# Residual x tiles asked for by GpSimd, a reordered prologue, an earlier bias load and later triangles in a transformer layer

### What does this kernel compute?

```python
x = x + _L0_attn_ref(_layernorm(x), Wq, Wk, Wv, Wo)   # rope, window of 512, softmax
x = x + _L0_ffn_ref(_layernorm(x), W0, bias0, W1, bias1)
# _L0_ffn_ref: D = gelu(X @ W0.T + bias0) in f16; E = D @ W1.T + bias1 in f16
```

### What was edited?

The residual's x tiles are asked for on GpSimd's queue, between its loads of attention output, under the same waits as before. In the prologue k weights are asked for after x tile 2 has landed, v weights after x tile 7; tiles 3, 7 and 11 are loaded and normalized in halves; the keys of statistics, norm, transpose and copies are set apart from each other; where ScalarE has a norm and a copy out of PSUM in one slot, the copy now comes first, and a Ln on a constant precedes everything; a few matmuls whose result nobody reads follow transposes 2, 3 and 6; a block's first k item waits for the second copies only at its third slot. The first bias tile of the second FFN product is asked for at unit 40 instead of 62. The triangle masks of most groups come four slots later, and with them the product with v. New semaphores (left out of the diff) count the halves.

```diff
 T_KEY = [k + 4 for k in S_KEY]
-G_KEY = [T_KEY[4 * g + 3] + (8 if 56 <= g < 58 else 14) for g in range(NGRP)]
+G_KEY = [T_KEY[4 * g + 3] + (8 if 56 <= g < 58 else 18) for g in range(NGRP)]
...

-TR_KEY = [-20, -15, -10, -5, 5, 8, 11, 14,
-          25, 29, 33, 37, 42, 46, 50, 54, 58, 62, 66, 70]
+TR_KEY = [-20, -15, -10, -5, 7, 8, 8, 10,
+          28, 32, 35, 38, 43, 48, 53, 57, 62, 67, 72, 78]
+TA_KEY = [k + 2 for k in TR_KEY]
+TD_KEY = [k + 2 for k in TR_KEY]
+ST_KEY = [k - 5 for k in TR_KEY]
+LN_KEY = [k - 3 for k in TR_KEY]
+LN_KEY[4:8] = [3, 5, 6, 7]
+TA_KEY[0:8] = [-17, -12, -7, -2, 6, 7, 8, 11]
+ST_KEY[4:8] = [0, 1, 3, 4]
+TD_KEY[4:8] = [2, 5, 6, 7]
+HALVED = (3, 7, 11)
+WARM = {2: 8, 3: 3, 6: 6}
...
 T_TR = table(enumerate(TR_KEY))
-T_TE = table((t, k + 2) for t, k in enumerate(TR_KEY))
-T_ST = table((t, k - 5) for t, k in enumerate(TR_KEY))
-T_NM = table((t, k - 4) for t, k in enumerate(TR_KEY))
-T_LN = table((t, k - 3) for t, k in enumerate(TR_KEY))
+T_TA = table(enumerate(TA_KEY))
+T_TD = table(enumerate(TD_KEY))
+T_ST = table(enumerate(ST_KEY))
+T_LN = table(enumerate(LN_KEY))
 T_YA = table((w, 4 * (NPROJ + w) + 4) for w in range(NWO))
 T_YS = table((w, 4 * (NPROJ + w) + 5) for w in range(NWO))
 T_NM2 = table((t, wq(t) + (22 if t < 15 else 18)) for t in range(16))
 T_LN2 = table((t, wq(t) + (23 if t < 15 else 19)) for t in range(16))
 T_YST = table((t, wq(t) + 20) for t in range(14))
 T_LST = table((t, wq(t) + (27 if t < 15 else 20)) for t in range(16))
-T_XL = table((t, max(wq(t) - 28, 0 if t == 0 else 4 * NPROJ + 1))
-             for t in range(16))
...
         def pe_transpose(tn, t, r):
-            if r == 0:
+            if t in HALVED and r == 0:
+                tn.wait_ge(fs["sLh"], HALVED.index(t) + 1)
+            else:
                 tn.wait_ge(fs["sLn"], t + 1)
-                if t == 0:
+                if t == 0 and r == 0:
...
                     tn.wait_ge(fs["sTe0"], 4 * b + 4)
-                    tn.wait_ge(fs["sTe1"], 4 * b + 4)
+            if u == 0 and kind == "k" and half == 0 and q == 2:
+                tn.wait_ge(fs["sTe1"], 4 * b + 4)
...
                 sc.wait_ge(fs["sTr"], 2 * t - 2)
-            sc.activation(lnb[t % 2][:], xb[XB[t]][:], AF.Identity,
-                          scale=rstd[:, t % 2:t % 2 + 1],
-                          bias=nmr[:, t % 2:t % 2 + 1]).then_inc(fs["sLn"], 1)
+            j = t % 2
+            if t in HALVED:
+                sc.activation(lnb[j][:, 0:1024], xb[XB[t]][:, 0:1024],
+                              AF.Identity, scale=rstd[:, j:j + 1],
+                              bias=nmr[:, j:j + 1]).then_inc(fs["sLh"], 1)
+                sc.activation(lnb[j][:, 1024:D], xb[XB[t]][:, 1024:D],
+                              AF.Identity, scale=rstd[:, j:j + 1],
+                              bias=nmr[:, j:j + 1]).then_inc(fs["sLn"], 1)
+            else:
+                sc.activation(lnb[j][:], xb[XB[t]][:], AF.Identity,
+                              scale=rstd[:, j:j + 1],
+                              bias=nmr[:, j:j + 1]).then_inc(fs["sLn"], 1)
...
             ins.then_inc(fs["sOpen"], 1)
+
+        def pe_warm(tn, n):
+            for _ in range(n):
+                tn.matmul(pv_bank, idh[:],
+                          idh[:, :].unsqueeze(1).broadcast_to([128, 4, 128]),
+                          start=True, stop=True)
...

-        def sp_xload(s, t):
+        def pool_xload(s, t):
...
                 s.dma_start(idh[:], idh_in).then_inc(fs["sCst"], 16)
-                for t in range(4):
+                for t in range(3):
                     s.dma_start(xb[t][:], x_ctx[t * 128:(t + 1) * 128, :]
                                 ).then_inc(sX[t], 16)
-                s.wait_ge(sX[2], 16)
+                s.dma_start(xb[3][:, 0:1024], x_ctx[384:512, 0:1024]
+                            ).then_inc(fs["sXh"], 16)
+                s.dma_start(xb[3][:, 1024:D], x_ctx[384:512, 1024:D]
+                            ).then_inc(sX[3], 16)
+                s.wait_ge(sXp[2], 16)
...
                 s.dma_start(bias0_s[:], bias0_t).then_inc(fs["sB0"], 16)
-                s.wait_ge(sXp[3], 16)
+                s.wait_ge(sXp[0], 32)
...
                         sp_ostore(s, g)
-                    for t in T_XL.get(q, ()):
-                        sp_xload(s, t)
...
                         sp_ystore(s, 13 + u // 3)
+                    if u == 40:
+                        s.wait_ge(sYs[3], 64)
+                        load_b1(s, 0)
...
                         load_a(s, 2)
-                        s.wait_ge(fs["sGst0"], 16 * 32)
-                        load_b1(s, 0)
...
                 def load_x(t):
+                    r0 = t * 128
                     g.wait_ge(fs["sLn"], XB_PREV[t] + 1)
-                    g.dma_start(xb[XB[t]][:], x_ctx[t * 128:(t + 1) * 128, :]
-                                ).then_inc(sXp[XB[t]], 16)
-
+                    if t in HALVED:
+                        g.dma_start(xb[XB[t]][:, 0:1024],
+                                    x_ctx[r0:r0 + 128, 0:1024]
+                                    ).then_inc(fs["sXhp"], 16)
+                        g.dma_start(xb[XB[t]][:, 1024:D],
+                                    x_ctx[r0:r0 + 128, 1024:D]
+                                    ).then_inc(sXp[XB[t]], 16)
+                    else:
+                        g.dma_start(xb[XB[t]][:], x_ctx[r0:r0 + 128, :]
+                                    ).then_inc(sXp[XB[t]], 16)
+
+                g.wait_ge(sX[2], 16)
                 load_w(0, "k", sWK)
-                g.wait_ge(sX[2], 16)
-                load_w(0, "v", sWV)
                 for t in range(4, NT0):
                     load_x(t)
                     if t == 7:
+                        load_w(0, "v", sWV)
...
                 pool_oload(g, 1, 0)
+                pool_xload(g, 0)
...
                         pool_oload(g, 1, 1)
-                for b in range(2, 5):
+                pool_oload(g, 2, 0)
+                for t in range(1, 4):
+                    pool_xload(g, t)
+                pool_oload(g, 2, 1)
+                for b, t0, t1 in ((3, 4, 7), (4, 7, 11)):
+                    for t in range(t0, t1):
+                        pool_xload(g, t)
                     pool_oload(g, b, 0)
                     pool_oload(g, b, 1)
+                for t in range(11, 16):
+                    pool_xload(g, t)
...
                         pe_transpose(tn, t, 1)
+                        if t in WARM:
+                            pe_warm(tn, WARM[t])
...
                 sc.wait_ge(fs["sEps"], 1)
+                sc.activation(sm[:, 13:14], eps_t, AF.Ln)
                 for q in range(Q0, Q1):
+                    for t in T_TA.get(q, ()):
+                        act_tevac(sc, t)
                     for t in T_LN.get(q, ()):
                         act_norm(sc, t)
-                    for t in T_TE.get(q, ()):
-                        act_tevac(sc, t)
...
                 for q in range(Q0, Q1):
-                    for t in T_TE.get(q, ()):
+                    for t in T_TD.get(q, ()):
                         dve_tevac(v, t)
                     for t in T_ST.get(q, ()):
-                        if t < 4:
-                            v.wait_ge(sX[t], 16)
-                        else:
-                            v.wait_ge(sXp[XB[t]], 16 * XB_USE[t])
                         for k in range(4):
+                            if t in HALVED and k == 0:
+                                v.wait_ge(fs["sXh" if t < 4 else "sXhp"],
+                                          16 * max(HALVED.index(t), 1))
+                            elif k == (2 if t in HALVED else 0):
+                                if t < 4:
+                                    v.wait_ge(sX[t], 16)
+                                else:
+                                    v.wait_ge(sXp[XB[t]], 16 * XB_USE[t])
                             dve_stats(v, t, k, xb[XB[t]][:, k * 512:(k + 1) * 512])
-                    for t in T_NM.get(q, ()):
```

More of the change, by code:

```diff
@@ L285, in build_nc @@
         fs = {n: ctx.enter_context(nc.semaphore(n)) for n in (
-            "sCst", "sOpen", "sSeed", "sRec", "sEps", "sTab", "sTab2", "sMsk", "sBn", "sAg", "sRs", "sNm", "sLn", "sTr",
+            "sCst", "sOpen", "sSeed", "sRec", "sEps", "sTab", "sTab2", "sMsk", "sBn", "sAg", "sRs", "sNm", "sLn", "sLh", "sXh", "sXhp", "sTr",
             "sTe0", "sTe1", "sItem", "sEv", "sRm", "sRope", "sS", "sPc",
```

### What does the profiler show before the change?

The page is one execution under the profiler, slowest core; times in us unless marked ns, Lnnn a source line. Parts: engine busy times, 40 slices in busy tenths (PEclk is TensorE's granted clock), DMA queues, the critical chain, the costliest instruction groups (busy, mean ns, idle before and its releaser), DMA issues.

```text
span 2786.9 us, 44308 instructions; the slowest of 8 cores (2764.4 to 2786.9 us)
## 1 busy us (share of the span) xinstructions
PE 2724.8 (98%) x14786; PEld 1407.1 (50%) x14786; DVE 1561.6 (56%) x2989; ACT 1015.1 (36%) x1822; POOL 194.2 (7%) x348
## 2 busy tenths in 40 slices
PE   5899999999999999899999999999999999999999
PEld 3566666666666654344444444444444444444444
DVE  5755655555555564355555655555555556655455
ACT  5856656566565652122222222222211111111111
POOL 1010000000000000000000000101000000010000
PEclk9999999999999999999999999999999999999999
DMA  9464444344445789788777666787468677977665
GB/s 248 140 101 79 79 75 78 68 72 77 77 76 102 135 236 205 207 217 189 164 155 155 150 139 139 155 165 161 127 175 225 171 173 181 253 175 198 166 171 178
DMA packets 291710, 420.66 MB, mean 151 GB/s; under 512 B 183840, under 2 KB 224800, under 8 KB 279200
## 3 DMA queue, kind: packets, MB, share of 16 engines
q0 software_dynamic: 51328, 176.18, 34.8%
q1 hardware_dynamic: 235648, 224.86, 29.4%
q10 hardware_dynamic: 4512, 16.78, 1.9%
HBM read 417.75 MB, written 92.27 MB: 183 GB/s over the span
## 4 chain that ended last, share of the span: by engine, by line
PE 88%; DMA 6%; DVE 2%; SPq 1%; issue 1%; ACT 1%; DVEq 0%; POOL 0%; ACTq 0%; POOLq 0%
PE pk L822 27%; PE pk L866 23%; PE pk L361 15%; PE pk L353 9%; PE ptr L866 4%; PE pk L385 3%; DMA l_sp<-lnb 2%; PE pk L441 2%; SPq L706 1%; DMA xb<-x_ctx 1%; PE pk L406 1%; DMA y_sp<-yb 1%; PE pk L409 1%; DMA pt<-pb 1%; PE pk L413 1%
## 5 line engine op out<-in xcount | busy, mean ns | idle before, releaser
L822 PE MATMUL pk<-xop,w0r 128*128 128x512 f16 x2048 | 473.5, 379 | 1.0 <-ACT ts L1237 1.0
L866 PE MATMUL pk<-w1s,aq 128*128 128x512 f16 x2048 | 466.4, 379 | 0.0
L822 PE MATMUL pk<-xop,w0s 128*128 128x512 f16 x1536 | 362.8, 379 | 0.0
L866 PEld LDWEIGHTS pk<-w1s,aq 128*128 128x128 f16 x2048 | 200.7, 98 | 242.4 <-issue 1.4
L822 PEld LDWEIGHTS pk<-xop,w0r 128*128 128x128 f16 x2048 | 200.3, 98 | 242.8 <-issue 1.4
L534 ACT ACTIVATE pb<-pk,sm 128x512 f16<-128x512 f32 x256 | 175.9, 687 | 200.7 <-DVE sm L616 199.9
L866 PE MATMUL pk<-w1s,as 128*128 128x512 f16 x1024 | 245.5, 380 | 3.2 <-DVE as L955 3.2
L822 PEld LDWEIGHTS pk<-xop,w0s 128*128 128x128 f16 x1536 | 150.3, 98 | 181.2
L385 PE MATMUL pk<-wo,oT 128*128 128x512 f16 x1024 | 228.1, 383 | 10.9 <-DVE yb L644 10.9
L513 ACT ACTIVATE pb<-pb,sm 128x512 f16<-128x512 f16 x256 | 185.0, 723 | 93.1 <-DVE sm L622 92.8
L616 DVE TENSOR_REDUCE sm<-pk 128x1 f32<-128x512 f32 x256 | 177.1, 692 | 27.4 <-DVE pk L611 1.4
(11 more groups left out here) (100 smaller groups left out, 3378.4 us busy)
## 6 DMA issues: line engine op xcount, KB each, us to landing
w0r<-w_l POOLq DMA_DIRECT2D x128, 512.0 KB, 7.1
aq<-g_sp SPq DMA_DIRECT2D x40, 1280.0 KB, 6.7
g_sp<-gst SPq DMA_DIRECT2D x64, 640.0 KB, 3.9
w1s<-w_l POOLq DMA_DIRECT2D x64, 512.0 KB, 10.1
aq<-g_sp SPq DMA_DIRECT2D x32, 960.0 KB, 6.7
xb<-x_ctx POOLq DMA_DIRECT2D x16, 1024.0 KB, 9.8
yb<-x_ctx SPq DMA_DIRECT2D x16, 1024.0 KB, 7.8
y_sp<-yb SPq DMA_DIRECT2D x16, 1024.0 KB, 10.0
```

The costliest lines, as they stand in the source:

```text
L822: ins = tn.matmul(bank(u, which), lhs[:, k, :], xblk(tp, rhs_blk)[:, k * 512:(k + 1) * 512], start=(first and k == 0), stop=(k == 7), skip ...
L866: ins = tn.matmul(f2_bank(u, which), alhs(u, lblk, k), w1blk(p0 + k, bblk), start=(first and k == 0), stop=(last and k == nk - 1), skip_gr ...
```

### How long did it take before?

| what | value |
|---|---|
| timed runs, median (lowest to highest) | 2801.42 us (2798.08 to 2843.92) |
| profiled execution, time | 2788.44 us |
| its span, slowest core (all cores) | 2786.9 us (2764.4 to 2786.9) |
| TensorE busy on core 1 | 2724.8 us (98%) |
| VectorE, ScalarE busy | 1561.6 us (56%), 1015.1 us (36%) |
| TensorE busy in 0 to 60 us, core 1 | 30.46 us, DMA share 0.96 |
| TensorE busy in 60 to 150 us, core 1 | 81.17 us, DMA share 0.48 |
| TensorE busy in 1100 to 1250 us, core 1 and core 0 | 138.16 us and 149.04 us |

### What did the forecast say?

TensorE, busy for 98% of the span, was taken to bound the kernel. From 2801.4 us, 16 us between the cores and net 8 us in the prologue and transpose slots were subtracted: about 2777 us, range 2761 to 2797 us.

### Faster or slower?

Faster: a run takes 1.1% less time than it did.

The changed kernel takes 2770.6 us (median of all 6 runs, lowest 2769.0); the ratio to the kernel before is 0.9889, with a 95% interval of 0.9869 to 0.9908. A repeat gave 0.989 (0.9859 to 0.9921), and another, on another chip, 0.9988 (0.9955 to 1.0022). In some of the executions that are left, of either kernel, the two cores of a pair (0 and 1, 2 and 3, and so on) have a mean granted clock of 0.983 to 0.993, mostly near 0.987, instead of 0.998, and such a pair ends mostly 15 to 30 us later.

The account below looks back on a forecast made before the run.

Parts of the forecast that it names:

- These make up most of the 22.5 us between the cores; I expect 16 us back: Core 1's residual-add wait (10.9 us), second-FFN-product start wait (3.2 us) and the clock falling after such idleness: 16 us back.
- the first explanation: Output projection: the residual x tile came late because SyncE requested it in order behind transposed loads waiting for stores.
- The bias tile can't be late: Start of the second FFN product: bias tile, asked for 22 units earlier, can't be late; core 1 lost 3.2 us there.
- The first projection some 6 us earlier: Prologue: with x alone ahead and the function table loaded early, the first projection starts some 6 us before 33.49 us.
- Later transpose slots save about 4 us: After the prologue's start: later transpose slots save about 4 us; later value and query weights give part of the gain back.
- The later triangles I take for nothing: Attention scores: moving the triangle masks to later slots was taken to gain nothing.
- The feared way to the other side: Value weights behind four x tiles stall first projections about 12 us; x requests still wait, so the residual stall stays: 2810 us.

### Why the prediction held, and which of its steps did not

**The total.** 2777 us was forecast, 2761 to 2797 as its range; 2770.6 us was measured. The total fell inside, but two of its terms were misplaced, and that it still came close is in part luck: 24 us were forecast, 31 measured, and a good part of the 31 has a cause that the forecast does not name. The sum also took its 24 us, read from an execution of 2788.4 us, off a median of 2801.4 us, and did not ask what the 13 us between the two were.

**The main cause of the measured 31 us is two things: a gain of the change's own, and a fall of the clock on one side of the comparison only.** The change's own gain is about 8 us in level executions, those in which no pair of cores has a mean granted clock near 0.987: they took 2768.1 against 2776.5 us on one chip. The other 20 or so go with such fallen pairs (0 and 1, 2 and 3, and so on; 0.998 is the rule), in executions of the kernel before. Where the repeat gave 0.989, all five counted executions of the kernel before had such a pair and took 2795 to 2806 us, while none of the changed kernel had. That the change prevents the fall is refuted: on the third chip five of eight executions of the changed kernel had it, three of sixteen of the kernel before, and the ratio was 0.9988. For the first comparison the clock of each timed execution of the kernel before was not recorded; its 2798 to 2804 us are what fallen pairs give elsewhere, so there the cause is likely and not shown. Its profiled execution, without such a pair and with a stall on two cores, took 2788.4 us.

**The change is worth more where both kernels have a fallen pair.** On the third chip the changed kernel then took 2783.1 against 2798.0 us, 14.9 us less: a fall cost it 15.0 us over its level executions, and the kernel before 21.5 us. Why it costs less was not tested.

**"These make up most of the 22.5 us between the cores; I expect 16 us back" failed.** The step took the wait of 10.9 us for a residual tile, seen on two cores of one execution, for a standing cost. That trace was read rightly: behind the wait the granted clock fell too, to a mean of 0.85 and 0.81 in the two windows of 10 us from 1120 us on, against 1.00 on core 0. In the trace after the change the wait is gone, and the output projection of core 1 is 13.9 us shorter. But with the move to GpSimd as the only change the kernel took 3.4 us more in level executions, and with the move undone in the changed kernel it took 2769.2 us, no more than with it (2768.1 to 2770.3 us in three comparisons). Such a stall is an event of some executions: of 30 level executions of the kernel before on two chips, 7 took over 2781.5 us with one core late; all 10 of the changed kernel stayed at or under 2772.4 us. That these 7 are this stall is likely, but was not traced. That the move keeps it away is not shown either: in eight level executions with the new prologue and SyncE's requests none took over 2777.3 us.

**What makes the stall stays open.** Request order on SyncE, the first explanation, is not enough: with the last attention load held back, tile 9 asked for at 1111 us landed in 7.5 us. The attention load in front, the second, is not enough: forced in front on all eight cores, it made no wait over 0.8 us, and in the stalled trace itself it was in front on two more cores, by 2.5 and 10.9 us, that did not wait. A lead of 0.2 to 0.6 us, on three cores of two traces with the new prologue and SyncE's requests, made no wait either. On the stalled core 1 the load, the tile and two stores took 24 to 28 us each.

**"The bias tile can't be late" held.** Before, VectorE sat idle for 9.23 us on core 1 until that tile landed at 2015.55 us, and the sums that TensorE waited 3.2 us for stood behind it. After the change no core waits at the start of the second FFN product. Waits for sums of up to 2.0 us are left some 400 to 600 us further on.

**"The first projection some 6 us earlier" was twice too much.** It is 3.04 us earlier on core 1. The reason given, that k weights share the transfers of the first x tile, was wrong for that tile: with them held back, it lands at 9.24 us against 9.21 us. The second tile's statistics do start earlier, at 12.92 against 14.34 us. The early table load takes 1.28 us out of the first tile's chain, and the first transpose starts 1.25 us earlier, at 15.85 us. The Trainium skill, "ScalarE: Activation LUTs", section "What ACT_TABLE_LOAD costs", puts a load at about 1283 ns; the trace agrees, with 1.28 us. The fourth tile's norm starts 2.1 us earlier (25.90 against 28.03 us), and the projection no longer stands idle for 1.25 us behind a copy on ScalarE.

**"Later transpose slots save about 4 us" did not show.** With the new prologue alone, the output projection starts 3.1 us earlier in the mean over the cores, no more than the first projection does.

**"The later triangles I take for nothing" failed.** They are the second half of the change's own gain. With only the masks put back, the changed kernel takes 2775.0 us; with the masks late and x on SyncE, 2769.2 us on the same chip. The mechanism is VectorE's order: a mask waits for a transposed load, and a merge that TensorE needs stands behind it. TensorE waited 1.7 to 3.7 us a core for that merge in the kernel before, 3.4 to 7.6 us with the move to GpSimd alone, and at most 0.8 us with the later slots, whichever queue asks for x. So the later slots gain something by themselves, and they also hide what the move costs; the prediction priced the two parts apart.

**The sum, put right.** Prologue 4.7 us (level pairs 2766.7 and 2775.3 us before, 2761.9 and 2770.7 with it alone, on one chip), masks and bias tile 1.9 and 4.4 us more (2760.0 and 2766.3 us with all; earlier and later core of a pair), the move to GpSimd nothing. These are medians of 12 to 16 pairs, and the kernel before differs by up to 2.4 us between chips. The feared way to the other side, a stall of 12 us for v weights, came to 1.8 us on core 1.

### What carries over to other kernels?

A wait that ends a chain on two of eight cores of one execution is a sample, not a cost; the spans of all cores over many executions tell how often it comes. Read the granted clock of each core beside every time before crediting a change. When a transfer is asked for earlier, look at what stands in order behind the work that waits for the transfers it delays.

### What did the runs show of the hardware?

The fall of the clock was not expected. In the execution of the kernel before with tile 9 held back, TensorE of core 4 was busy for 1.90 us of the 4 us from 88 to 92 us, ran from 92 to 96 us at a granted clock of 0.50, which is the lower of the two levels of 1.2 and 2.4 GHz, and from 96 us at 0.81, which is neither, into the window from 240 to 260 us; the core ended about 20 us late. Core 0 was busy for 0.76 us of the same 4 us and stayed at 1.00, so idle time alone does not bring the fall; what does stays open.

In that execution all four cores of a die fell. In a traced execution of the changed kernel with x asked for by SyncE, cores 2 and 3 alone did (mean clock 0.987 and 0.988), beside 0.998 on cores 0 and 1 of their die. The Trainium skill, "TensorE: Matmul & The Clock Gate", section "Seeing it yourself", tells of a limiter that takes a whole die to 13/16 of the clock; the level agrees (0.81 in both traces), the extent in the first of them only, and in both the clock came back to 1.00 while the matmuls went on.

The two cores of a level pair end apart: at 2766.5 and 2774.9 us in the median for the kernel before, at 2761.0 and 2764.5 us, the least seen, for the changed one.
